# New instruction orders on all engines of a two-network graph kernel

## The diff under test

The step functions keep their arithmetic, but each now decides by its own turn or unit whether it runs, and the loop of every engine calls them in a new order, with turns from -4 to UNITS+5 and steps from up to four different turns in one pass. The second network of a unit is two turns behind its first. The ring of input units has seven places for six. The first five z2 tiles of every unit are normalised by VectorE and the last five by ScalarE; before, VectorE took all ten in the turns that load source rows. The semaphores of halves are split in two. The replicated first-layer weight blocks are made by VectorE out of N1 at the start. A path `by_blocks` for z2 is added, and it is chosen for no unit.

```diff
-RING = 6
+RING = 7
+def by_blocks(unit):
+    return False
...
-def act_tiles(turn):
-    if turn < 1 or within(turn, LOAD) is not None or (within(turn, LAST + 1) is not None and turn + 1 < PAIRS):
-        return range(0)
-    return range(HALF, UNIT)
+def act_tiles(unit):
+    return range(0 if by_blocks(unit) else HALF, UNIT)
...
 # TensorE, per turn
-                if late is not None: key_rows(turn, 1)
-                first layer of turn; spread_src 0; gathered(0); edge_rows 0
-                second_layer F0; key_rows 0; gathered(1); second_layer F1
-                sums of both halves ("side"); messages 0
-                third layer N0; z2 F2; third layer N1; z2 F1
-                sources 0; edge_rows 1; w1 of F2 and F1 (turn - 1)
-                sources 1; messages 1; W2 of N0; spread_src 1; W2 of N1
+            for turn in range(FIRST_TURN, END_TURN):
+                blocks_w1(turn - 1)
+                edge_rows(turn - 1, 1)
+                key_rows(turn - 1, 0)
+                sources(turn - 1, 0)
+                summed(turn - 1, 1)
+                messages(turn - 1, 0)
+                third_layer(turn - 1, 0)
+                messages(turn - 1, 1)
+                tiles_z2(turn - 2, 0)
+                tiles_z2(turn - 2, 1)
+                third_layer(turn - 1, 1)
+                edges_z1(turn, 0)
+                tiles_w1(turn - 2, 0)
+                tiles_w1(turn - 2, 1)
+                spread_src(turn - 1, 1)
+                gathered(turn, 0)
+                sources(turn - 1, 1)
+                key_rows(turn - 1, 1)
+                edge_rows(turn, 0)
+                first_layer(turn)
+                last_layer(turn - 2, 0)
+                last_layer(turn - 2, 1)
+                gathered(turn, 1)
+                edges_z1(turn, 1)
+                edges_first(turn, 0)
+                last_sources(turn, 0)
+                edges_first(turn, 1)
+                second_layer(turn, 0)
+                spread_src(turn, 0)
+                summed(turn, 0)
+                last_sources(turn, 1)
+                second_layer(turn, 1)
...
 # VectorE, per turn
+                own_statistics(turn - 1, 1)
+                add_gathered(turn, 0)
+                side_statistics(turn - 1)
+                scan(turn, 0)
+                all_moments(turn - 1)
+                look_up(turn - 1, 1)
+                add_second(turn - 2, 0)
+                rows_ahead(turn + 3, 0)
+                add_second(turn - 2, 1)
+                scan(turn, 1)
+                sum_messages(turn - 1, 0)
+                mean_rows(turn, 0)
+                add_sources(turn, 0)
+                add_gathered(turn, 1)
+                normalise_second(turn - 1)
+                look_up(turn, 0)
+                turn_later(turn + 1, 0)
+                add_last_sums(turn)
+                sum_messages(turn - 1, 1)
+                add_sources(turn, 1)
+                normalise_first(turn + 1, 0)
+                mean_rows(turn, 1)
...
+                add_first(turn, 0)
+                rows_ahead(turn + 3, 1)
+                own_statistics(turn, 0)
+                mix(turn - 1, 0)
+                add_first(turn, 1)
+                mix(turn - 1, 1)
+                turn_later(turn + 1, 1)
```

More of the change, by code:

```diff
@@ L83, in layer_of @@
     return None, None
[L86 to L123, removed]
@@ L126, with of_rows, of_nodes, of_edges @@
[L126 to L129, removed]
+def of_rows(unit):
+    return 0 <= unit < UNITS
+def of_nodes(unit):
+    return 0 <= unit < PAIRS
+def of_edges(unit):
+    return PAIRS <= unit < UNITS
+def by_blocks(unit):
+    return False
+def by_tiles(unit):
+    return of_rows(unit) and not by_blocks(unit)
+def searching(turn):
+    return within(turn, SEARCH) is not None
+def loading(turn):
+    return within(turn, LOAD) is not None
@@ L130 @@
+FIRST_TURN, END_TURN = -4, UNITS + 6
+COUNT, _filled = {}, Counter(N0=3, N1=1)
+for _turn in range(FIRST_TURN, END_TURN):
+    for _name, _what, _behind, _there in FILLS:
+        if _there(_turn - _behind) and (_name, _turn - _behind, _what) not in (("F0", 0, "h1"), ("F1", 0, "h1")):
             _filled[_name] += 1
-            COUNT[_name, _turn, _what] = _filled[_name]
+            COUNT[_name, _turn - _behind, _what] = _filled[_name]
+        elif _there(_turn - _behind):
+            assert not _filled[_name]
+            _filled[_name] = COUNT[_name, 0, "h1"] = 1
@@ L330, in _ @@
         def _(sp):
-            sp.dma_start(own_rows(0), unit_rows(x, 0)).then_inc(x_in[0], 16)
+            for unit in range(2):
+                sp.dma_start(own_rows(unit), unit_rows(x, unit)).then_inc(x_in[unit], 16)
             sp.wait_ge(consts_dve, 1)
@@ L359, in load @@
             def load(unit):
+                if not 4 <= unit < UNITS:
+                    return
                 b = unit % RING
@@ L389, in load_edges, with store @@
-            def load_edges(pair, turn):
-                if pair == EUNITS - 1:
-                    sp.wait_ge(edges_copied, 32)
[L393 to L398, removed]
+            def store(unit):
+                if not of_nodes(unit):
+                    return
+                for k in range(2):
+                    sp.wait_ge(done[f"N{k}"], nth(f"N{k}", unit, "second"))
+                if unit == PAIRS - 1:
+                    for b in range(RING):
+                        sp.wait_ge(y_out[b], 16 * len(range(b, PAIRS - 1, RING)))
+                sp.dma_start(unit_rows(out, unit), own_rows(unit)).then_inc(y_out[unit % RING], 16)
@@ new lines, in load_edges @@
+            def load_edges(turn, u):
+                if not mailing(turn):
+                    return
+                c = 2 * within(turn, LAST + 1) + u
+                if c >= 2:
+                    name = ("F2", "F0")[u]
+                    sp.wait_ge(full[name], nth(name, turn - 1, f"ea{u}"))
+                if c == CHUNKS - 1:
+                    sp.wait_ge(edges_copied, 32)
+                rows = slot_rows(edge_tail, 0) if c == CHUNKS - 1 else slot_rows(edge_attr, c)
+                sp.dma_start(er[:, u], rows).then_inc(er_in[u], 16)
@@ L414, in load_sums @@
                     sp.dma_start(TD[:, 2, u], slot_rows(table[2], 2 * d + u)).then_inc(td2_in, 16)
[L416 to L443, removed]
+            for turn in range(FIRST_TURN, END_TURN):
+                store_sums(turn - 1, 0)
+                keep_gathered(turn - 1)
+                load(turn + 3)
+                load_sources(turn, 0)
+                load_edges(turn, 1)
+                load_last_sums(turn + 1)
+                load_sources(turn + 1, 1)
+                store_sums(turn, 1)
+                load_sums(turn + 1)
+                load_edges(turn + 1, 0)
+                store(turn - 2)
             for unit in range(UNITS - RING, UNITS):
@@ L631, in key_rows @@
             def key_rows(turn, u):
-                if turn == SEARCH:
+                if not searching(turn):
+                    return
+                if turn == SEARCH and u == 0:
                     pe.wait_ge(dkeys_ready, 1)
@@ new lines, in summed, with last_sources @@
+            def summed(turn, u):
+                if not summing(turn):
+                    return
+                l, pair = layer_of(turn)
+                pe.wait_ge(scanned, CHUNKS * l + 2 * pair + u + 1)
+                claim(f"N{u}", turn, "side")
+                width = K1 if l == 0 else H
+                tall(f"N{u}", S[:, u], WN[:, 0:width], width)
+            def last_sources(turn, u):
+                if not last_rows_in(turn):
+                    return
+                claim(f"N{u}", turn, "side")
+                tall(f"N{u}", state[:, cols(2 * within(turn, LAST) + u)], WS[:, 0:H], H)
@@ new lines, in blocks @@
+            def blocks(names, w, zt):
+                for j in range(H // 32):
+                    for i in range(4):
+                        rows, lo = slice(32 * i, 32 * i + 32), 512 * (i % 2)
+                        last = nc.tensor.matmul(F[names[i // 2]][0:H, lo:lo + COLS // 2], w[rows, j, :],
+                                                zt[rows, j].rearrange("p t r -> p (t r)"),
+                                                start=j == 0, stop=j == H // 32 - 1)
+                        if j == H // 32 - 1 and i % 2:
+                            last.then_inc(full[names[i // 2]], 1)
@@ new lines, in first_layer, with edges_z1 @@
+            def first_layer(unit):
+                if not 1 <= unit < PAIRS:
+                    return
+                for half in range(2):
+                    pe.wait_ge(z1t_full[half], unit + 1)
+                claim("F0", unit, "h1")
+                claim("F1", unit, "h1")
+                blocks(("F0", "F1"), W4, z1t)
+            def edges_z1(unit, k):
+                if not of_edges(unit):
+                    return
+                pe.wait_ge(z1_full[k], unit + 1)
+                claim(f"F{k}", unit, "z1")
```

(192 more changed lines are left out.)

745 lines of the change are left out of this document (327 added, 418 removed).

## What the kernel has to compute

```python
h = relu(ln(x))                                   # first network: three layers, relu between them
for i in range(3):
    deg = maximum(segment_sum(1, dst), 1)
    h = h @ W_self.T + b + (segment_sum(h[src], dst) / deg) @ W_neigh.T
    if i < 2: h = relu(h)
x = x + h
h = relu(ln(x))                                   # second network
msg = relu(h[src] + edge_attr @ W_edge.T + b_edge)
g = (1 + eps) * h + segment_sum(msg, dst)
out = x + relu(g @ W1.T + b1) @ W2.T + b2
```

## The kernel as it stood

| what | value |
|---|---|
| median of 3 runs | 1060.55 us (1058.82 to 1063.15) |
| profiled execution, its time | 1057.02 us |
| its span | 1055.2 us |
| TensorE (PE) busy | 954.8 us, 90% |
| VectorE (DVE) busy | 823.1 us, 78% |
| ScalarE (ACT) busy | 656.2 us, 62% |
| GpSimd (POOL) busy | 649.4 us, 62% |
| mean granted TensorE clock | 0.941 of full |

### One profiled run, no edit

How to read it: one execution, slowest core, us unless ns; L and a number is a source line. 1 busy time by engine, 2 the same in 40 slices (tenths; PEclk the granted TensorE clock), 3 DMA queues, 4 the chain that set the end, 5 groups by cost and what they waited for, 6 DMA issues and landing times.

```text
span 1055.2 us, 19835 instructions
## 1 busy us (share of the span) xinstructions
PE 954.8 (90%) x6590; PEld 728.6 (69%) x6590; DVE 823.1 (78%) x3062; ACT 656.2 (62%) x1359; POOL 649.4 (62%) x612
## 2 busy tenths in 40 slices
PE   2899999998989999999999999987899999978983
PEld 1677777776766777776777777755677777766762
DVE  5769999999776888887687878776488888967860
ACT  4556777667656767676667676756466656635750
POOL 0655554555475667677776566772344588877765
PEclk9689999999789999999899999998699999989995
DMA  4423433344234344444445343533355666346500
GB/s 131 118 83 118 139 108 105 97 125 132 82 105 155 110 122 115 126 112 136 125 130 146 96 129 92 142 109 118 113 150 167 162 172 158 90 126 170 135 29 27
DMA packets 131721, 126.81 MB, mean 120 GB/s; under 512 B 104911, under 2 KB 107937, under 8 KB 131523
## 3 DMA queue, kind: packets, MB, share of 16 engines
q1 hardware_dynamic: 111658, 96.46, 30.6%
q0 software_dynamic: 19136, 28.89, 11.4%
q10 hardware_dynamic: 826, 0.19, 0.1%
HBM read 76.68 MB, written 49.47 MB: 120 GB/s over the span
## 4 chain that ended last, share of the span: by engine, by line
PE 56%; DVE 23%; ACT 8%; POOL 5%; issue 4%; SPq 1%; DMA 1%; POOLq 0%; DVEq 0%
PE N L592 21%; PE F L575 15%; PE F L688 6%; DVE st L958 6%; PE F L569 5%; DVE S L1043 5%; PE F L586 4%; PE F L578 4%; POOL out L517 3%; DVE z L1130 3%; DVE hits L1021 2%; DVE R L1010 2%; POOL G L499 2%; ACT z L811 2%; ACT state L788 1%
## 5 line engine op out<-in xcount | busy, mean ns | idle before, releaser
L499 POOL DMA_INDIRECT G<-neigh_table,q_idx x300 | 315.0, 1050 | 192.3 <-issue 85.3
L484 POOL DMA_INDIRECT xg<-in_x,x_idx x200 | 216.6, 1083 | 166.6 <-ACT zx L856 83.4
L1010 DVE TENSOR_TENSOR R<-R,N 128x480 f32<-128x480 f32 x200 | 124.3, 642 | 73.3 <-PE N L592 73.3
L958 DVE BATCH_NORM_STATS2 st<-R 128x6 f32<-128x96 f32 x1000 | 164.6, 243 | 9.0 <-DMA R<-in_x 4.9
L811 ACT ACTIVATE z<-R,shift,rstd 128x96 f32<-128x96 f32 x400 | 157.1, 458 | 0.4 <-DVE shift L987 0.4
L819 ACT ACTIVATE h<-F,bias 96x640 f32<-96x640 f32 x80 | 58.8, 784 | 149.6 <-PE F L688 149.6
L517 POOL DMA_INDIRECT out<-R,end_idx x98 | 115.3, 1177 | 38.7 <-issue 28.6
L1043 DVE TENSOR_TENSOR_SCAN S<-same,S,state 97x640 f32<-97x640 bf16 x60 | 93.0, 1549 | 38.4 <-ACT state L788 37.4
L586 PE MATMUL F<-h,WS 97*97 97x512 f32 (+1 forms) x320 | 102.5, 449 | 17.5 <-ACT h L819 16.6
L788 ACT ACTIVATE gb<-F 97x640 f32<-97x640 f32 x100 | 69.9, 699 | 63.1 <-PE F L569 45.9
L569 PE MATMUL F<-ident,z 128*97 128x128 f32 x600 | 89.0, 285 | 12.1 <-ACT z L856 9.3
(11 more groups left out here) (139 smaller groups left out, 1837.2 us busy)
## 6 DMA issues: line engine op xcount, KB each, us to landing
R<-in_x SPq DMA_DIRECT2D x40, 480.0 KB, 5.1
out<-R SPq DMA_DIRECT2D x40, 480.0 KB, 2.8
neigh_table<-T SPq DMA_DIRECT2D x60, 240.0 KB, 2.5
TD<-neigh_table SPq DMA_DIRECT2D x60, 240.0 KB, 4.2
x_slots<-xg SPq DMA_DIRECT2D x20, 480.0 KB, 4.5
G<-neigh_table,q_idx POOLq DMA_INDIRECT x300, 2.6
R<-x_slots SPq DMA_DIRECT2D x10, 480.0 KB, 4.0
XS<-x_slots SPq DMA_DIRECT2D x20, 240.0 KB, 4.9
```

Source lines behind the costliest of these rows:

```text
L484: pool.indirect_dma_start(out=xg[:, u, k, :], out_offset=None, in_=x, in_offset=bass.IndirectOffsetOnAxis(ap=x_idx[:, n * UNIT + k:n * UNI ...
L499: pool.indirect_dma_start(out=G[:, c % GB, k, :], out_offset=None, in_=table[l], in_offset=bass.IndirectOffsetOnAxis(ap=q_idx[:, c * HALF ...
L958: last = nc.vector.bn_stats(st[:, col + k, :], rows[:, k, :])
```

## A guess before measuring

TensorE was taken to set the pace, with only its idle time to win. Terms of 8, 8, 8 and 6 us summed to 30 us, giving 1031 us, range 1008 to 1058 us.

## Measured

Faster: a run takes 6.3% less time than it did.

The changed kernel took 991.88 us (median of 4 runs, 987.92 to 995.65) against 1059.68 us for the kernel before in the same session. The ratio is 0.937 with a 95% interval of 0.930 to 0.944: 6.3% faster. The profiled execution took 995.65 us and its span is 993.8 us, 61.4 us less than before.

A forecast was written before the change was run, and what follows sets the result against it.

The forecast's parts named there:

- The step that failed: Whole kernel: matmuls keep their number, so only TensorE's idle time outside edge-work turns, about 100 us, can be won.
- The neighbour-layer turns: From 480 to 690 us: TensorE is busy 206.0 of 210 us, so a new order can take almost nothing out.
- the stretches from 240 to 480 and from 850 to 1000 us: These stretches hold 10.5 and 11.7 us of TensorE idle time; 8 us to be won from both.
- The turns that load source rows: From 60 to 240 us: moving 50 of VectorE's 300 z2 instructions to ScalarE wins 8 of 12.5 us idle.
- The turns with little side work: From 690 to 800 us: TensorE idles 16.2 us as layers wait for the previous drain; 8 us to be won.
- The second network two turns behind: From 690 to 800 us: gives TensorE other work for the gaps between layers, the source of that stretch's 8 us.
- The start and the end: Some 42 us idle; earlier first blocks and a second network in the last statistics' gap win 6 us.
- The other side: In 30 layer turns, unready steps ahead of ready ones cost 1 us each; ends near 1068 us; slower: chance 0.18.

## Looking back

### Why the prediction was right in direction and wrong in size

The prediction was 1031 us, within 1008 to 1058 us, and faster with a chance of 0.73. It was faster, but by 6.3%, so that the time of 991.88 us lies below the range. The main cause of the gain is that the new orders, taken together, leave TensorE fewer and shorter waits, and that its clock then stays at full speed. By one trace of each, half speed cost up to 47 us before and up to 11 us after (the last 55 us left out), while TensorE's idle time fell from 100.4 to 82.0 us, net of two new waits of 8.83 and 9.45 us. That the waits lower the clock was shown directly: with useless transposes put into the waits of eight turns of the kernel before, and no other step moved, it took 1033.57 us, a ratio of 0.975 or some 26 us, and turns of 17.61 and 20.64 us took 15.97 us at a clock of 1.00. In its trace 19.4 us of the gain lie where the filled turns are. So the clock is worth roughly 20 to 36 of the 61 us, an estimate from these figures; whether it is the larger part isn't shown.

The page "TensorE: Matmul & The Clock Gate" of the Trainium skill, in its section "Part 1: The HAM clock gate", says that the clock is set by how busy the engine has been lately, and that 1.2 GHz is the clock of an idle engine. The traces agree that waiting brings the fall: before, the clock was at 0.76 in a turn with waits of 1.65 and 1.87 us, and with these filled it was at 1.00. But the engine was not idle in the plain sense: it was busy for 17.03 of the 20.64 us.

**The step that failed** is the premise that the matmuls do not change in number, so that only the 100 us of idle time could be won, of which the sum took 30 us. Idle time fell by 18.4 us, less than that. Busy time is not fixed work: with two more recorded matmuls it fell by 43 us, of which up to 36 us are matmuls that no longer ran at half speed. The profile gave the clock, 0.95 from 240 to 480 and 0.89 from 690 to 800 us, and the prediction even named the 0.89, but no term of the sum priced it.

**The neighbour-layer turns** from 480 to 690 us were put at nothing, since TensorE was busy 206.0 of 210 us there, and those ahead of 480 us fell under a term of 8 us for the stretches from 240 to 480 and from 850 to 1000 us. Such a turn became 17.28 for 17.77 us, 10 us over 19 of them, half of it ahead of unit 24. A turn of the kernel before was busy 17.56 us for the same 130 matmuls at full clock, so even there a busy share of 99% held 0.28 us a turn that was not needed. More came ahead of these turns: turn 13, which had run at a clock of 0.81, went from 19.41 to 13.44 us.

**The turns that load source rows** were put at 8 us, because VectorE gives z2 tiles away. From the start of unit 2 to that of unit 11 they brought 16.3 us, and the reason was mostly another one. With the sharing alone the kernel before stayed at its time (ratio 1.002), and with it undone in the changed kernel a turn lost 0.5 of its 1.75 us. What carries these turns is the order: with W2 put back ahead of the next first blocks in the changed kernel, one wait of 1.71 us came back and such a turn, at full clock, took 21.84 for 20.12 us.

**The turns with little side work** were put at 8 us, for the wait on the drain of the first blocks (the 24 matmuls that start a unit). The wait was named rightly and the size was off: turns 35 to 38 brought 24 us. Turn 35, at full clock, gave 3.2 us; turns 36 and 37, with the same matmuls, gave 4.9 and 7.9 us, because they had run partly at half speed. The 1.87 us wait for ScalarE's z2 tiles in these turns, which went as well, was in no term.

**The second network two turns behind** was credited as other work for the gaps. In TensorE's order that is mainly one step: z2 and W1 still stand at the third layer as before, and only W2 comes behind the next unit's first blocks. This place is worth about half of the gain within the new orders (without it the changed kernel took 1038.97 us, ratio 0.970, in runs from 1020.92 to 1043.59 us), but with W2 moved there alone the kernel before took 1131.63 us, since VectorE's unchanged order added W2's result ahead of work that TensorE waited for.

**The start and the end** were put at 6 us together, out of "some 42 us" of idle time (by the stretches it is 44.5 us). From the first blocks of unit 39 to the end of the span, which takes in the stretch from 850 to 1000 us too, 12.3 us were won. Two waits of 5.70 and 3.42 us for edge attributes at 934 and 963 us before are gone after, which no term had. Up to the last matmul it was 17.4 us; 5.1 us of that went again, since the last scatters follow 1.29 us apart, as the prediction had said they might. The start lost: unit 2 began 5.1 us later. In ScalarE's new order the ten z1 tiles of unit 1 stand ahead of the drains of unit 0's first blocks, and TensorE waits 8.8 us for those. The change from the second to the third neighbour layer lost 6.3 us, where TensorE now waits 9.45 us for a gather. GpSimd issues row gathers there with only 0.30 us between them, ones for other rows until 482.1 us, and the first of this layer at 482.45 us. Neither loss was foreseen.

**The other side**, a head-of-order wait of 1 us in each of 30 neighbour-layer turns, did not come; those turns became shorter. One such wait did come, the one of 9.45 us: TensorE's step on the first half of the gathered rows stands there ahead of the next first blocks. That such a loss is possible was also shown by the move of W2 alone.

What stays open is the share of each remaining step: ScalarE's order was tried once (z2 ahead of z1 in the kernel before, 1059.05 us, unchanged, the wait moved on by one step), VectorE's not by itself. The seventh place in the ring of inputs was not tried alone either; VectorE's statistics waited 4.9 us for input rows before and 0.2 us after.

### What to carry to other kernels

Where TensorE bounds a kernel, read the granted clock beside the busy share: time at half speed hides inside busy time, and short waits can cost more through the clock than by themselves (here 3.6 us of waiting in a turn, and up to 4.7 us more for the clock). Filling the waits with useless matmuls is a cheap way to price that part, and here the kernel gained 2.5% with it. In kernels with a fixed order on each engine, a step moved on one engine alone may only move the wait or make a new one; move its producers and its consumers with it.

### What the runs showed of the hardware that was not expected

TensorE's clock fell although no single wait in turns 35 to 37 was longer than 1.87 us. The same waits did not lower it each time: turn 35 ran at 1.00, turn 36 at 0.90, turn 37 at 0.76. Transposes whose result nobody reads, put into the waits, kept it at 1.00 in turns 36 and 37. Runs of one kernel differ with it too: the changed kernel with W2 put back took from 1020.92 us at a mean clock of 0.967 to 1043.59 us at 0.930.
